# Six adding scatters moved from the late steps of a graph and expert kernel into its tail

### What is the reference?

```python
def gnn(x, src, dst, w):                       # x: layernorm of the rows
    h = x @ w_nbr
    agg = segment_sum(w[:, None] * h[src], dst, num_segments=3125)
    return agg + x @ w_own + bias
x = x + gnn(layernorm(x), src, dst, edge_weight)

def ffn(x):                                    # x: layernorm of the rows
    top_p, top_idx = top_k(softmax(x @ Wr + br), 2)
    weights = top_p / top_p.sum()
    xe = layernorm(x) * ln_g[e] + ln_b[e]
    y[e] = gelu(xe @ W1[e] + b1[e]) @ W2[e] + b2[e]
    return sum(weights[k] * y[top_idx[k]] for k in (0, 1))
x = x + ffn(layernorm(x))
```

### Which lines change?

`LATE` is tiles 21, 23, 25, 27, 29 and 31. Their scatters are left out of steps 18 to 23 and issued in the tail, each behind one of the scatters of tiles 36 to 41. Their outputs are kept in the columns of `xs` that held the first six row tiles, once these have been stored; `y_idx` gets a column for each tile. The semaphore of the scatters counts in the new order (`added`).

```diff
+    LATE = list(range(EARLY - 19, EARLY - 8, 2))
+    ADDS = ([a for a in range(FIRST) if a not in LATE] + [a for k, late in enumerate(LATE) for a in (FIRST + k, late)]
+            + list(range(FIRST + len(LATE), MT)))
+    def added(a):
+        return ADDS.index(a) + 1
...
-        y, y_idx = sb("y", NY * D), sb("y_idx", NY, I32)
+        y, y_idx = sb("y", NY * D), sb("y_idx", MT, I32)
...
+        def outputs_of(a):
+            if a in LATE:
+                return xs[:, LATE.index(a) * D:(LATE.index(a) + 1) * D]
+            return y[:, a % NY * D:(a % NY + 1) * D]
...
             def add_rows(a):
                 pool.wait_ge(m_y, a + 1)
-                if a:
-                    pool.wait_ge(m_sum, 16 * a)
+                if added(a) > 1:
+                    pool.wait_ge(m_sum, 16 * (added(a) - 1))
...
-                k = a % NY
                 pool.indirect_dma_start(
-                    out=out, out_offset=bass.IndirectOffsetOnAxis(ap=y_idx[:, k:k + 1], axis=0),
-                    in_=y[:, k * D:(k + 1) * D], in_offset=None, compute_op=ALU.add).then_inc(m_sum, 16)
+                    out=out, out_offset=bass.IndirectOffsetOnAxis(ap=y_idx[:, a:a + 1], axis=0),
+                    in_=outputs_of(a), in_offset=None, compute_op=ALU.add).then_inc(m_sum, 16)
...
-                if a:
+                if a and a - 1 not in LATE:
                     add_rows(a - 1)
...
-            for a in range(FIRST, SURE):
+            for a in ADDS[ADDS.index(FIRST):ADDS.index(SURE)]:
                 add_rows(a)
...
-                    pool.wait_ge(m_sum, 16 * a + 16)
+                    pool.wait_ge(m_sum, 16 * added(a))
...
             def rows_back(a):
-                k, w = a % NY, a % NW
-                at, back = y[:, k * D:(k + 1) * D], xe[:, a % NX * ROW:(a % NX + 1) * ROW]
+                w = a % NW
+                at, back = outputs_of(a), xe[:, a % NX * ROW:(a % NX + 1) * ROW]
                 dve.wait_ge(m_o, a + 1)
-                if a >= NY:
-                    dve.wait_ge(m_sum, 16 * (a - NY + 1))
+                if a in LATE:
+                    dve.wait_ge(x1_out, 16 * (LATE.index(a) + 1))
+                elif a >= NY and a - NY not in LATE:
+                    dve.wait_ge(m_sum, 16 * added(a - NY))
                 dve.tensor_tensor(at, ps_o[:, 0, 0:D], wx[:, w * WX + AT_B2:(w + 1) * WX], ALU.add).then_inc(m_yb, 1)
-                dve.tensor_copy(y_idx[:, k:k + 1], back[:, D:D + 1])
+                dve.tensor_copy(y_idx[:, a:a + 1], back[:, D:D + 1])
```

### What does the profiler show before the change?

The page is one execution under the profiler, slowest core; times in us unless marked ns, Lnnn a source line. Parts: engine busy times, 40 slices in busy tenths (PEclk is TensorE's granted clock), DMA queues, the critical chain, the costliest instruction groups (busy, mean ns, idle before and its releaser), DMA issues. The chain is left out here.

```text
span 823.4 us, 15248 instructions
## 1 busy us (share of the span) xinstructions
PE 675.9 (82%) x4670; PEld 636.2 (77%) x4670; DVE 440.4 (53%) x2294; ACT 239.2 (29%) x726; POOL 519.0 (63%) x529
## 2 busy tenths in 40 slices
PE   0056647678998999989999999989998987999982
PEld 0046646668998998889888998889888976999971
DVE  7556655656565655655666556674667365441100
ACT  4451111112332333223332233222322233434330
POOL 7526777777677777777777777777777724222220
PEclk9998877889999999999999999999999998999995
DMA  9805665377557665775577556774677446666630
GB/s 298 293 23 189 213 215 160 110 237 239 162 161 229 225 194 141 227 237 164 167 227 238 188 153 219 237 220 138 205 235 229 131 136 199 213 193 193 200 87 7
DMA packets 57011, 155.08 MB, mean 188 GB/s; under 512 B 10784, under 2 KB 34848, under 8 KB 49248
## 3 DMA queue, kind: packets, MB, share of 16 engines
q1 hardware_dynamic: 27840, 88.16, 31.0%
q0 software_dynamic: 29088, 65.89, 28.9%
HBM read 132.85 MB, written 21.16 MB: 187 GB/s over the span
## 5 line engine op out<-in xcount | busy, mean ns | idle before, releaser
L306 POOL DMA_INDIRECT G<-tab,idx x368 | 354.1, 962 | 132.9 <-issue 111.2
L949 PE MATMUL ps_agg<-S,G 128*128 128x128 f32 x1568 | 214.2, 299 | 86.7 <-DMA G<-tab,idx 43.8
L949 PEld LDWEIGHTS ps_agg<-S,G 128*128 128x128 f32 x1568 | 204.2, 212 | 91.4 <-DMA G<-tab,idx 48.0
L870 ACT ACTIVATE hid_t<-ps_h,wx 128x128 f32<-128x128 f32 x416 | 118.9, 368 | 319.9 <-PE ps_h L1022 319.9
L1038 PE MATMUL ps_o<-w_sb,hid_t 128*128 x832 | 195.3, 389 | 5.0 <-issue 5.0
L1022 PE MATMUL ps_h<-xe_t,wx 128*128 128x128 f32 x1664 | 195.8, 276 | 0.9 <-issue 0.9
L1022 PEld LDWEIGHTS ps_h<-xe_t,wx 128*128 128x128 f32 x1664 | 192.4, 192 | 2.8 <-issue 1.2
L1038 PEld LDWEIGHTS ps_o<-w_sb,hid_t 128*128 128x128 f32 x832 | 159.0, 196 | 27.1 <-issue 6.6
L363 POOL DMA_INDIRECT out<-y,y_idx x52 | 83.8, 1612 | 101.5 <-DMA out<-y,y_idx 44.4
L553 DVE TENSOR_SCALAR S<-iota_f,rel,wgt_sb 128x128 f32<-128x128 f32 x392 | 129.0, 363 | 1.4 <-issue 1.4
L720 DVE TENSOR_TENSOR y<-ps_o,wx 128x256 f32<-128x256 f32 x52 | 22.1, 425 | 176.0 <-PE ps_o L1038 147.4
(11 more groups left out here) (119 smaller groups left out, 551.6 us busy)
## 6 DMA issues: line engine op xcount, KB each, us to landing
wx<-W1x SPq DMA_DIRECT2D x52, 1158.0 KB
w_sb<-W SPq DMA_DIRECT2D x8, 1024.0 KB, 6.9
xe<-buckets SPq DMA_DIRECT2D x52, 129.0 KB, 4.9
G<-tab,idx POOLq DMA_INDIRECT x368
xs<-x SPq DMA_DIRECT2D x5, 640.0 KB, 9.1
tab<-wx SPq DMA_DIRECT2D x5, 640.0 KB, 7.7
out<-xs SPq DMA_DIRECT2D x25, 128.0 KB
buckets<-pad POOLq DMA_DIRECT2D x8, 129.0 KB, 2.5
```

The lines of the kernel that those rows point to most:

```text
L306: pool.indirect_dma_start(out=to, out_offset=None, in_=rows, in_offset=bass.IndirectOffsetOnAxis(ap=at, axis=0)).then_inc(done, 16)
L870: act.activation(hid_t[:, (k * KH + j) * P:(k * KH + j + 1) * P], ps_h[:, j // 4, j % 4 * P:(j % 4 + 1) * P], ACT.Gelu, bias=wx[:, w * WX ...
L949: last = pe.matmul(ps_agg[:, g % 2, d * P:(d + 1) * P], G[:, s * D + d * P:s * D + (d + 1) * P], S[:, s * P:(s + 1) * P], start=(k == 0 an ...
```

### How long did it take before?

| what | before |
|---|---|
| median time | 822.25 us |
| the profiled execution: its time, its span | 825.27 us, 823.4 us |
| mean granted clock of TensorE | 0.941 of full |
| PE, DVE, ACT, POOL busy | 82%, 53%, 29%, 63% of the span |
| from 622 to 649 us: PE busy, POOL busy | 24.50, 20.91 of 27 us |
| from 701 to 759 us: PE busy, POOL busy | 58.00, 12.85 of 58 us |
| last tiles: start of `rows_back` of tiles 48, 49, 50, 51 | 780.33, 787.58, 794.82, 809.38 us |
| indirect scatter into `out`, issue to landing, whole span | 3.7 to 7.5 us, median 5.4 us |

### Faster or slower?

The kernel now needs 2.6% more time.

| what | before | after |
|---|---|---|
| median time | 822.80 us (4 runs) | 846.37 us (4 runs) |
| ratio to before | | 1.0256, 95% interval 1.0166 to 1.0345 |
| the profiled execution: its time, its span | 825.27 us, 823.4 us | 848.63 us, 846.8 us |
| mean granted clock of TensorE | 0.941 | 0.930 |
| first and last scatter of the tail | 701.68, 810.47 us | 704.10, 833.77 us |

What follows compares the result with a forecast made beforehand. The prediction took POOL's unbroken issue to bound the late steps and the serial scatter chain to have no slack in the tail. 25.3 us added minus 7.5 us returned made 17.8 us slower, 822.25 to 840.0 us, range 828 to 852.

Steps and rivals of the forecast that it cites:

- the main term: In the tail, the chain of scatters grows from 15 to 21 links, 134.1 us in all, 25.3 us more than before.
- the refund: In the late steps, removing six scatters frees 11.6 us of POOL, of which 7.5 us comes back as an earlier tail.
- The tail's chain has no slack, and six more links lengthen it: In the tail, each scatter waits for the last to land, just keeping up with TensorE's 7.25 us tile; six links are added.
- Twelve links beside a weight load at 7.2 us and nine without at 5.3, 134.1 us in all: In the tail, twelve weight loads give 12 links at 7.2 us and 9 at 5.3 us, 25.3 us more than before.
- Buffers do not hide it, and from about the eighth tail tile VectorE waits: In the tail, an output buffer frees when the scatter four tiles back lands, so VectorE waits, and TensorE behind it.
- The steps give back 7.5 of the 11.6 us that the six scatters took on POOL: In the late steps, TensorE waited only 10.6 us for rows and becomes the limit, so the tail starts 7.5 us earlier.
- The sum, 17.8 us, to 840.0: Whole kernel: 25.3 us added in the tail minus 7.5 us from the steps, so 822.25 becomes 840.0 us.
- The way to a faster kernel, links of 5.3 us throughout and the full 11.6 us back: Tail and steps: 21 links take 111.3 us, steps return 11.6 us, ending near 813 us; chance of over 0.3% faster 0.06.

### Why the forecast came out right: the main term right, the refund too large

The measured cause is the chain of adding scatters in the tail. Each waits until the one before it has landed, and the change made 21 links of 15: the stretch from the first to the last scatter grew from 108.8 to 129.7 us, by 20.9, while the kernel went from 822.8 to 846.4 us. With the six scatters issued at the same places but into another table, out of the chain, the kernel took 822.3 us, against 824.7 for the kernel before in the same batch of runs, and the stretch 105.8. So it is the waiting, not POOL's issue, the bytes or the place of the outputs. Why an adding scatter must wait at all no run here shows. The Trainium skill, "DMA: Bandwidth & Descriptors", section "Rules for kernel authors", says that an add by DMA reads and later writes its target with nothing holding the bytes in between, so that the earlier DMA's semaphore has to be awaited.

Point by point:

- *The tail's chain has no slack, and six more links lengthen it.* Right of the changed kernel, where the work that ended last runs from scatter to scatter. Before the change it ran through TensorE: the scatters only kept pace, and the last of them waited 10.07 us for the last tile, so that its link took 11.6 us. With 5.3 us in its place, as in the two links ahead of it, the 15 links would have taken 102.5 us, an estimate; this small slack of some 6 us took up part of the six added links.
- *Twelve links beside a weight load at 7.2 us and nine without at 5.3, 134.1 us in all.* The count was right and the sizes nearly so: the trace has 129.7, with 85.4 us for the twelve (forecast 86.4) and 44.3 for the nine (47.7). In the middle of the tail a link without a load took 4.6 us. The 5.3 us that stood for it came from the very last scatters, where POOL also reads a flag and branches for each tile: in the last three links the landing took 3.8 us, and the other 1.5 to 1.6 us of a link passed on POOL's own queue.
- *Buffers do not hide it, and from about the eighth tail tile VectorE waits.* Right: tile 43, the eighth, came 11.7 us after the one before it instead of 7.25, and VectorE's waits for landed scatters in the tail rose from 28.6 to 74.3 us. These stalls follow from the chain and do not make the time: with eight output buffers they fell from 74.3 to 16.8 us, and the kernel still took 843.2 us, with a chain of 126.6.
- *The steps give back 7.5 of the 11.6 us that the six scatters took on POOL.* This step failed. With the six scatters left out altogether, neither in the steps nor in the tail, the kernel gained 2.7 us (0.1 to 5.3), so 7.5 is outside the interval. The forecast took POOL's issue time for the limit, TensorE's 10.6 us of waiting for gathered rows for what could be won, and TensorE for the next limit. But POOL issues the bucket scatters ahead of the second half of the first eight gathers of a step, and they wait for places that come from TensorE's ranks through VectorE. The six scatters stand behind those gathers in each step: without them POOL came to the next bucket scatters earlier and waited 9.3 us for the places where it had waited 0.6, and TensorE still waited 9.2 us for gathered rows. With the bucket scatters moved behind those gathers, and the six scatters left out, this wait was gone. But the kernel took 819.7 us against 821.3 without the move, and the two intervals overlap: the order on POOL explains where the wait came from, and what else holds the steps stays open.
- *The sum, 17.8 us, to 840.0.* That this sum is so close is in part luck, since two terms that were both too large nearly cancel: 20.9 minus 2.7 is 18.2. The rest of the measured 23.6 lies inside the measurement, whose interval is 1.7% to 3.5% of 822.8, that is 14 to 28 us. In the profiled pair the changed kernel was 4.6 us late before the first scatter was left out; from 360 to 410 us its granted clock was 0.86 and then 0.93, where the kernel before had 0.93 and 1.00.
- *The way to a faster kernel, links of 5.3 us throughout and the full 11.6 us back.* Neither came: ten of the twelve links beside a load stayed above 7 us, since the number of weight loads does not change, and the refund was a quarter of that.

### What carries over to other kernels?

Before moving work to where an engine looks idle, ask what that engine waits for: POOL was busy 12.85 of 58 us in the tail, but its scatters were a serial chain with hardly any slack, and each one added to it waits for a full landing. Count links, and price each by what else moves at the time. And before counting freed issue time as a gain, follow the order on that queue to its next wait; if this hangs on the engine that is to be sped up, the time freed behind it turns into waiting there.

### What did the runs show of the hardware?

In the changed kernel a 128-row adding scatter took 4.5 or 4.6 us from start to next start when no load moved beside it, in five links in the middle of the tail, and 7.1 to 8.4 us in ten of the twelve links in which a 1,158 KB weight load did. Slowing the tiles therefore shortened some of the links: with TensorE held back, two scatters shared one load, a long and a short link in turn. With eight buffers TensorE ran ahead and the loads came early instead, and the short links stood in one run at the end; the sum hardly changed, 126.6 for 129.7 us. Two adding scatters into different tables in flight at once did not visibly slow each other: six such pairs left the tail's main chain at 105.8 us.
